# A soft mixture of experts behind two attentions: logits with slots on partitions, softmaxes in that layout, expert output splits first

### What is the reference?

```python
x = x + xattn(layernorm(x), ctx, ctx)        # 512 queries, 8192 keys, D = 512, then W, b
x = x + attn(layernorm(x))                   # 16 heads, causal, decayed
x = x + ffn(layernorm(x))

def ffn(x):                                  # E = 8 experts, 256 slots each, hidden 2048
    xn = rmsnorm(x, norm_gamma)
    sn = rmsnorm(slot_embeds, slot_norm_gamma)
    logits = einsum('bnd,esd->bnes', xn, sn)
    dispatch = softmax(logits, axis=1)                         # over the tokens
    combine = softmax(logits.reshape(b, n, e * s), axis=-1)    # over all 2048 slots
    slots = einsum('bnd,bnes->besd', xn, dispatch)
    h = gelu(einsum('besd,edh->besh', slots, w1) + b1)
    eo = (einsum('besh,ehd->besd', h, w2) + b2).reshape(b, e * s, D)
    return einsum('bmd,bnm->bnd', eo, combine)
```

### What was edited?

The embeddings are loaded a second time, already turned (`slot_turned`), and split without the norm; the norm's factor goes into the scale of the exponential and of the copy of the logits. The logits have slots on partitions. The dispatch softmax is taken along the free axis from PSUM, scaled by GpSimd and turned before its split; slots are split straight from PSUM. The combine softmax takes its maxima over tiles on VectorE and its sums on GpSimd and one matmul, and needs no turning. Loads of the expert weights start earlier. In the experts, the split of the expert output stands before the split of a weight chunk on ScalarE and VectorE.

```diff
-TURNS: all ("sn", t, bank) entries
...
+                if N_VAL + 12 <= n:
+                    i = n - N_VAL - 12
+                    sp.wait_ge(squares_ready, 4 * (i + 1))
+                    sp.dma_start(st_raw[i].rearrange("p c n -> p (c n)"), slot_turned[i]).then_inc(st_loaded[i], 16)
...
-            sp.wait_ge(slot_lo, 1)
+            sp.wait_ge(xn_lo, QT)
             load_second(0)
-            sp.wait_ge(slot_lo, 3)
-            sp.wait_ge(slot_mm, 4 * (MC - 1))
             for i in range(2, E * HC):
+                if i in (2, 3):
+                    sp.wait_ge(disp_turned, 4 * (i + 1))
                 load(N_EXP + i)
...
 # GpSimd
+            for s in range(ST):
+                pool.wait_ge(disp_inverted, s + 1)
+                nc.gpsimd.tensor_scalar(disp_tile(s), disp_tile(s), slot_rec[:, s:s + 1], SLOT_UP,
+                                        ALU.mult, ALU.mult).then_inc(disp_scaled, 1)
+            for p in range(PIECES_OF_ROWS):
+                add_rows(p)       # token_sums += each of two tiles of L
+            for p in range(2, PIECES_OF_ROWS):
+                rows_low(p)       # low part of two tiles of combine weights
...
 # ScalarE
-                    scale_slots(range(4 * (j - 12), 4 * (j - 11)))
+                    slots_turned_high(j - 12)
...
+            def logit_tile(s):
+                act.wait_ge(disp_biased, s + 1)
+                if s >= 8:
+                    act.wait_ge(disp_turned, 4 * (s // 4 - 1))
+                nc.scalar.activation(disp_tile(s), psum[:, s % 4, :], ACT.Exp, bias=slot_bias[:, s:s + 1],
+                                     scale=sq_rec[:, s:s + 1], accum_out=slot_sum[:, s:s + 1]).then_inc(disp_exp, 1)
+                nc.scalar.activation(L[:, s, :], psum[:, s % 4, :], ACT.Copy,
+                                     scale=sq_rec[:, s:s + 1]).then_inc(logit_kept, 1)
+            for k, (g, c) in enumerate(STEPS):
+                slots_high(g, c)
+                if g + 1 < MC:
+                    disp_high(g + 1, c)
+                if 0 <= k - FIRST_EXP < PIECES_OF_ROWS:
+                    combine_exp(k - FIRST_EXP)
+                if k >= FIRST_HIGH:
+                    combine_high(k - FIRST_HIGH)
...
                 hidden(i)
+                if hc == 1 and e:
+                    out_high(e - 1)
                 if i + 3 < E * HC:
                     hi_part(N_EXP + i + 3)
-                if hc == 1 and e:
-                    out_high(e - 1)
...
 # VectorE
+                if j == KC - 1:
+                    for i in range(3):
+                        slots_turned_low(i)
...
+            def slot_maxima(s):
+                dve.wait_ge(logit_mm, s + 1)
+                link(nc.vector.tensor_reduce(slot_max[:, s:s + 1], psum[:, s % 4, :], AX.X, ALU.max))
+                nc.vector.tensor_scalar(slot_bias[:, s:s + 1], slot_max[:, s:s + 1], sq_neg[:, s:s + 1], EXP_UP,
+                                        ALU.mult, ALU.add).then_inc(disp_biased, 1)
+            def disp_low(g, q):
+                dve.wait_ge(disp_hi, 4 * g + q + 1)
+                nc.vector.tensor_tensor(disp_16[g % 2][1][:, q, :], psum[:, 4 + q % 2, :],
+                                        disp_16[g % 2][0][:, q, :], ALU.subtract).then_inc(disp_lo, 1)
...
                 hidden_low(i)
-                if i + 3 < E * HC:
-                    lo_part(N_EXP + i + 3)
                 if hc == 0 and e:
                     keep_out(e - 1)
                 if hc == 1 and e:
                     out_low(e - 1)
+                if i + 3 < E * HC:
+                    lo_part(N_EXP + i + 3)
...
 # TensorE
+            for s in range(4):
+                logits(s, left)
             pe.wait_ge(proj_kept, 2 * QT)
             turn("xn", 2)
             turn("xn", 3)
+            wait_turned("xn", 3)
+            for s in range(4):
+                logits(s, right)
+            logits(4, whole); logits(5, whole); logits(6, whole)
+            turn_disp(0, 0)
+            ...
+            for c in range(DC):
+                slot_products(0, c)
+                turn_disp(1, c)
+            for s in range(12, ST):
+                logits(s, whole)
+            for k, (g, c) in enumerate(STEPS):
+                slot_products(g, c)      # waits for disp_lo 4 * (g + 1)
+                if k == 0:
+                    turn_token_maxima()
+                if k == 1:
+                    spread(4, row_max).then_inc(token_mm, 1)
+                if g + 1 < MC:
+                    turn_disp(g + 1, c)
-            turn_maxima, spread_maxima, dispatch_sums, turn_combine
```

More of the change, by code:

```diff
@@ L215, in program @@
         se_nat = view(S, 4, 16, F32, ST, 512)
+        st_raw = [view(S, 4 + 4 * i, 4, F32, DC, 512) for i in range(MC)]
         y_nat = view(S, 4, 4, F32, QT, H, HD)
@@ L311, in program @@
         xn_lo = sem("xn_lo")
+        st_loaded = [sem(f"st_loaded{i}") for i in range(MC)]
+        st_hi = sem("st_hi")
+        st_lo = sem("st_lo")
         logit_mm = sem("logit_mm")
         logit_kept = sem("logit_kept")
[L314 to L320, removed]
+        disp_biased = sem("disp_biased")
+        token_max_step = sem("token_max_step")
         disp_exp = sem("disp_exp")
+        disp_inverted = sem("disp_inverted")
+        disp_scaled = sem("disp_scaled")
+        disp_turned = sem("disp_turned")
         disp_hi = sem("disp_hi")
@@ L383, in program, with disp_tile, rows_piece @@
         halves = [range(0, QT // 2), range(QT // 2, QT)]
[L385 to L393, removed]
+        def disp_tile(s):
+            return disp[:, s % 8, :]
+        def rows_piece(p):
+            return L[:, 2 * p:2 * p + 2, :]
         @block.sync
@@ L508, in _, with add_rows, rows_low @@
                                         ALU.subtract).then_inc(head_lo, 1)
[L511 to L517, removed]
+            for s in range(ST):
+                pool.wait_ge(disp_inverted, s + 1)
+                nc.gpsimd.tensor_scalar(disp_tile(s), disp_tile(s), slot_rec[:, s:s + 1], SLOT_UP,
+                                        ALU.mult, ALU.mult).then_inc(disp_scaled, 1)
+            def add_rows(p):
+                pool.wait_ge(comb_exp, p + 1)
+                for s in (2 * p, 2 * p + 1):
+                    if s == 0:
+                        continue
+                    other = L[:, 0, :] if s == 1 else token_sums[:, :]
+                    if s > 1:
+                        pool.wait_ge(sums_step, s - 1)
+                    nc.gpsimd.tensor_tensor(token_sums[:, :], other, L[:, s, :], ALU.add).then_inc(sums_step, 1)
+            def rows_low(p):
+                pool.wait_ge(comb_hi, p + 1)
+                nc.gpsimd.tensor_tensor(comb_16[1][:, 2 * p:2 * p + 2, :], rows_piece(p),
+                                        comb_16[0][:, 2 * p:2 * p + 2, :], ALU.subtract).then_inc(comb_lo, 1)
+            for p in range(PIECES_OF_ROWS):
+                add_rows(p)
+            for p in range(2, PIECES_OF_ROWS):
+                rows_low(p)
         @block.scalar
@@ L589, in exponentials, with slots_turned_high @@
                 nc.scalar.activation(s, s, ACT.Exp, bias=exp_up[:, 0:1], scale=DOWN / D ** 0.5).then_inc(exp_done, 1)
[L591 to L596, removed]
+            def slots_turned_high(i):
+                act.wait_ge(st_loaded[i], 16)
+                act.wait_ge(p_lo, 10)
+                act.wait_ge(sum_kept, 1 + 10 * CT)
+                nc.scalar.activation(snT[0][:, :, 512 * i:512 * (i + 1)], st_raw[i], ACT.Copy,
+                                     scale=UP).then_inc(st_hi, 1)
             exponentials(1)
@@ L705, in _ @@
             norm_roots(1)
[L706 to L718, removed]
@@ L720, in disp_high, with tokens_high @@
-            def disp_high(g, half):
-                act.wait_ge(disp_exp, 2 * g + half + 1)
+            turn_hi("xn", 2, tT[0])
+            turn_hi("xn", 3, tT[0])
+            nc.scalar.activation(table[:, 1:2], exp_up[:, 0:1], ACT.Exp)
+            def tokens_high(t):
+                act.wait_ge(z_rows, t + 1)
+                act.wait_ge(factor_ready, t // 2 + 1)
+                nc.scalar.activation(xn_nat[0][:, t, :], nat[:, t, :], ACT.Copy,
+                                     scale=factor_up[:, t:t + 1]).then_inc(xn_hi, 1)
@@ L722, in disp_high @@
+            def disp_high(g, q):
+                act.wait_ge(disp_turned, 4 * g + q + 1)
                 if g >= 2:
                     act.wait_ge(slot_mm, 4 * (g - 1))
[L725 to L747, removed]
@@ new lines, in combine_exp, with combine_high @@
+            def combine_exp(p):
+                act.wait_ge(comb_shift, p + 1)
+                nc.scalar.activation(rows_piece(p), rows_piece(p), ACT.Exp, bias=exp_up[:, 0:1]).then_inc(comb_exp, 1)
+            def combine_high(p):
+                act.wait_ge(comb_exp, p + 1)
+                nc.scalar.activation(comb_16[0][:, 2 * p:2 * p + 2, :], rows_piece(p), ACT.Copy).then_inc(comb_hi, 1)
+            for s in range(4):
```

(174 more changed lines are left out.)

388 lines of the change are left out of this document (129 added, 259 removed), and 10 rows, old and new, of the table TURNS.

### What did one profiled run look like?

The page is one execution under the profiler, slowest core; times in us unless marked ns, Lnnn a source line. Parts: engine busy times, 40 slices in busy tenths (PEclk is TensorE's granted clock), DMA queues, the critical chain, the costliest instruction groups (busy, mean ns, idle before and its releaser), DMA issues.

```text
span 839.5 us, 12874 instructions; the slowest of 8 cores (828.7 to 839.5 us)
## 1 busy us (share of the span) xinstructions
PE 790.5 (94%) x5332; PEld 492.3 (59%) x5332; DVE 606.3 (72%) x679; ACT 463.9 (55%) x641; POOL 188.8 (22%) x94
## 2 busy tenths in 40 slices
PE   4999999989999998998988799999999999999997
PEld 3544444443444443457456655555688888888886
DVE  5877777779768877577599898988675746564662
ACT  3211111136556797635489745667586766686772
POOL 0000000008976666730057500004310000000000
PEclk9999999999999999999999999999999999999999
DMA  5522222223466222222840000001385367336600
GB/s 174 167 101 101 101 100 101 101 100 108 127 215 186 94 103 97 100 82 101 193 110 2 2 2 1 1 1 51 101 251 158 132 214 249 114 140 251 236 17 13
DMA packets 17626, 94.32 MB, mean 112 GB/s; under 512 B 2336, under 2 KB 2848, under 8 KB 7712
## 3 DMA queue, kind: packets, MB, share of 16 engines
q1 hardware_dynamic: 17568, 93.50, 34.0%
HBM read 89.04 MB, written 0.26 MB: 106 GB/s over the span
## 4 chain that ended last, share of the span: by engine, by line
PE 55%; DVE 16%; ACT 12%; DMA 8%; issue 5%; SPq 3%; DVEq 0%; ACTq 0%
PE psum L1398 17%; PE psum L1400 16%; PE psum L1399 16%; DMA raw<-in_first_stream 7%; DVE wlo L871 2%; SPq L458 2%; DVE A L871 2%; ACT whi L529 2%; ACT S L589 2%; ACT A L662 2%; DVE S L994 2%; ACT A L604 2%; DVE S L1333 2%; ACT A L529 2%; DVE A L999 1%
## 5 line engine op out<-in xcount | busy, mean ns | idle before, releaser
L529 ACT ACTIVATE whi<-raw 128x2048 f16<-128x2048 f32 x52 | 99.1, 1906 | 193.3 <-PE psum L1400 168.2
L494 POOL TENSOR_TENSOR run_sum<-run_sum,S 128x512 f32<-128x512 f32 x64 | 119.4, 1866 | 233.9 <-ACT S L569 191.0
L871 DVE SCALAR_TENSOR_TENSOR wlo<-raw,whi 128x2048 f16<-128x2048 f32 x51 | 121.5, 2383 | 52.2 <-ACT whi L529 52.2
L1398 PE MATMUL psum<-whi,A 128*128 128x512 f16 x288 | 110.4, 383 | 7.8 <-DVE A L999 5.1
L1399 PE MATMUL psum<-wlo,A 128*128 128x512 f16 x288 | 110.6, 384 | 0.0
L1400 PE MATMUL psum<-whi,A 128*128 128x512 f16 x288 | 110.4, 383 | 0.0
L1398 PE MATMUL psum<-A,whi 128*128 128x512 f16 (+1 forms) x272 | 100.7, 370 | 4.9 <-DVE wlo L910 4.9
L1399 PE MATMUL psum<-A,whi 128*128 128x512 f16 (+1 forms) x272 | 100.7, 370 | 0.0
L1400 PE MATMUL psum<-A,wlo 128*128 128x512 f16 (+1 forms) x272 | 100.6, 370 | 0.0
L1398 PE MATMUL psum<-S,whi 128*128 128x256 f16 (+1 forms) x304 | 85.3, 281 | 2.3 <-DVE S L901 2.3
L1399 PE MATMUL psum<-S,whi 128*128 128x256 f16 (+1 forms) x304 | 85.3, 281 | 0.0
(11 more groups left out here) (191 smaller groups left out, 1515.1 us busy)
## 6 DMA issues: line engine op xcount, KB each, us to landing
raw<-in_ctx_stream SPq DMA_DIRECT2D x32, 1024.0 KB, 5.9
raw<-in_first_stream SPq DMA_DIRECT2D x16, 1024.0 KB, 10.7
A<-in_first_stream SPq DMA_DIRECT2D x16, 1024.0 KB, 14.5
S<-in_second_stream SPq DMA_DIRECT2D x8, 1024.0 KB, 6.7
raw<-in_square_stream SPq DMA_DIRECT2D x5, 1024.0 KB, 5.8
S<-in_slot_embeds SPq DMA_DIRECT2D x4, 1024.0 KB, 9.8
S<-A SPq DMA_DIRECT2D x32, 128.0 KB, 2.3
A<-in_x SPq DMA_DIRECT2D x4, 256.0 KB, 4.7
```

The costliest lines, as they stand in the source:

```text
L494: nc.gpsimd.tensor_tensor(run_sum[:, :], run_sum[:, :], S[:, tile, :], ALU.add).then_inc(sum_kept, 1)
L529: nc.scalar.activation(flat(w[u][0]), raw[u], ACT.Copy, scale=1.0 if n == N_WQ else UP).then_inc(split_hi, 1)
L871: nc.vector.scalar_tensor_tensor(flat(w[u][1]), raw[u], UP, flat(w[u][0]), ALU.mult, ALU.subtract).then_inc(split_lo, 1)
L1398: nc.tensor.matmul(out_, lhs[0], rhs[0], start=start, stop=False)
```

### How long did it take before?

| | us |
|---|---|
| time, median of 3 runs (862.19 to 863.17) | 862.83 |
| span of the profiled execution, slowest core | 839.5 |
| TensorE busy | 790.5 (94%) |
| VectorE busy | 606.3 (72%) |
| ScalarE busy | 463.9 (55%) |
| GpSimd busy | 188.8 (22%) |

### Did it help?

New time over old: 1.0414, so slower.

The changed kernel takes 898.44 us (891.42 to 899.02, 6 runs) against 862.69 us (861.87 to 863.80, 6 runs): ratio 1.0414, 95% interval 1.0389 to 1.0439. It is 36 us slower.

The account below looks back on a forecast made before the run. TensorE was taken to bound the kernel where the change acts; 5 us net before the experts plus 4 us in them made 9 us off 862.8, so 854 us, expected range 847 to 862.

Parts of the forecast that it names:

- TensorE is hardly idle here, so an instruction taken off its queue shortens the run.: From the last layer norm to the experts, removed TensorE instructions save time unless a new wait fills the gap; 5 us net.
- some 15 us of instructions: Last layer norm to experts: dispatch-sum matmuls, most small column-maxima matmuls and embedding transposes leave TensorE; about 15 us gross.
- 4 us of waits at two group borders: Dispatch weights: after a group's last transpose an eviction and a subtraction delay the slot products; about 2 us per border.
- 3 us for the second pair of token tiles: First logits: they want all tokens after only four half tiles, so TensorE waits for these tiles; about 3 us lost.
- 3 us of other load: ScalarE, VectorE and GpSimd carry more per logit tile, and three embedding low parts precede the attention output; 3 us lost.
- The rival that was named, GpSimd slowing VectorE: Logit tiles: VectorE takes 3.5 us instead of some 2.6, 14 us lost, ending at 868 us; chance of slower 0.13.
- Splitting the expert output first returns 4 us.: Experts: splitting the output ahead of the weights returns about 4 of 5.7 us that combine products waited for its low half.
- the 5 us net between the layer norm and the experts: That stretch: TensorE instructions removed, less the new waits and the added load on other engines; about 5 us gained.

### Why was the prediction wrong?

The prediction was 9 us faster, 854 us; measured was 36 us slower.

**The main cause is TensorE's granted clock**, the share of its full speed that the chip allows it. In the changed kernel it stands at 0.81 over three stretches of about 160 us, in the timed runs of the kernel before, on two of three chips, mostly over one. On one chip the changed kernel took 897.8 us and the kernel before 861.8 us. With three low parts of the embeddings made earlier on VectorE, and GpSimd's low parts of the combine weights held back, the changed kernel took 862.4 us on that chip, with not one of 24 pairs of cores at the clock of three stretches (0.89), where 14 of 20 were. Two pairs were at that of two stretches. That those two placements together bring the second and third stretch is shown by this; which of the two brings which isn't, since each alone ran only on a chip that gave almost no 0.81. How much of the 36 us is clock can be read from cores that escaped: in the same runs of the changed kernel, pairs without a stretch ended at 837 to 843 us, and those with three at 894 to 897 us (one pair at 887 and 888). Three stretches cost some 54 us there, one costs the kernel before some 22 us (837.5 to 860 us). The difference is 32 us, and with the 4 us that the change costs at full clock (below) it makes the 36.

**Why these placements matter is not settled.** Beside each stands a gap that the kernel before does not have. Before the attention output VectorE spends 6.7 us on the three low parts (L998 below), and TensorE, without the embedding transposes that it used to do there, waits 3.2 us for the scaled output (L1035) and restarts at 0.50:

```profile
381.36 6.68 DVE L998 SCALAR_TENSOR_TENSOR S<-S 128x2048 f16<-128x2048 f32 x3
387.96 0.17 DVE L1032 RECIPROCAL rcol<-psum 128x4 f32<-128x4 f32 x1
388.17 2.73 DVE L1035 TENSOR_SCALAR A<-psum,rcol 128x512 f32<-128x512 f32 x4
```

(This is the timeline of VectorE in the changed kernel.) At the start of the experts TensorE waits 4.7 us. But the gaps are not the reason by themselves. Such gaps, put into the kernel before, cost 14.5 us and brought no further stretch at 0.81 in three of five executions. In one execution of the changed kernel a pair began its third stretch at 588 us, with TensorE at 0.99 to 1.00 since 560 us, and the next pair had the gap of the experts and the fall to 0.50 and no third stretch. And the kernel with both placements changed still waits 3.2 us at 402 us and 2.6 us at 651 us on one of its cores and restarts at 0.50 both times, with 1.00 behind it. So the rule by which 0.81 is granted stays open. The rows of the pair that began at 588 us (core 0):

```profile
585.00:588.00 3.00, 3.00 (x16) 1.37 (x14) 1.07 (x3) 1.08 (x3) 0.00 (x0) 1.00 0.00 0
589.00:640.00 51.00, 47.72 (x204) 22.90 (x202) 28.21 (x42) 24.66 (x38) 22.04 (x15) 0.81 0.13 42
```

**"TensorE is hardly idle here, so an instruction taken off its queue shortens the run."** The prediction took some 15 us of instructions off between the layer norm and the experts and allowed 10 us for what comes: 4 us of waits at two group borders (the dispatch weights are turned in four groups of four tiles), 3 us for the second pair of token tiles and 3 us of other load (more work per logit tile, and three low parts of the embeddings ahead of the attention output). To see this stretch at full clock, take the changed kernel with the three low parts made earlier, on the chip that gave almost no 0.81. From 485 us to the first GELU, at 608 us, with which the experts begin, TensorE was busy for 110.3 us, where the kernel before was busy for 120.8 us up to its first GELU at 607 us (core 2 of each). Its waits were 12.9 us, where the kernel before waited some 2 us. So 10.5 us went and 10.7 us of waits came, and nothing was gained: the first GELU ran at 607 to 612 us on the eight cores, and at 607 to 611 us in the kernel before. That the busy time fell by less than 15 us is in part the clock: from 500 to 560 us it was 0.94 on average, against 1.00 before, which makes some 4 us (an estimate, 6% of 60 us).

Of the waits, 3.5 us stood at the two borders (foretold: 4) and 1.6 us at the second pair of tokens (foretold: 3). Not foretold one by one were 2.0 us for the first pair of tokens, 2.9 us in the first group, whose third turned tile waits for the low part of its first, which VectorE makes behind its work on the logit tiles, 1.4 us for the low part of a slot tile, and 0.9 us for the token maxima (a like wait of 0.8 us stood in the kernel before). Without that edit the changed kernel has the 3.2 us before the attention output on top.

**The rival that was named, GpSimd slowing VectorE, is real, but at another place.** A logit tile slowed little: its maxima took 684 ns, its low part 682 ns, and the running maximum over tiles 801 ns where one of the kernel before took 687 ns. At the start of the experts, beside GpSimd's low parts, two operations of VectorE took some 4 us more than alone, and that is most of the 4.7 us gap. The timelines of VectorE and then of GpSimd there, changed kernel:

```profile
638.53 3.24 DVE L865 SCALAR_TENSOR_TENSOR A<-A 128x2048 f16<-128x2048 f32 x1 [1.53 <-ACT A L550]
641.70 4.21 DVE L1306 SCALAR_TENSOR_TENSOR S<-S 128x2048 f16<-128x2048 f32 x1
645.84 3.14 DVE L1314 SCALAR_TENSOR_TENSOR S<-S 128x1024 f16<-128x1024 f32 x1
...
653.03 1.21 DVE L1314 SCALAR_TENSOR_TENSOR S<-S 128x1024 f16<-128x1024 f32 x1
```

```profile
639.58 11.38 POOL L532 TENSOR_TENSOR S<-S 128x1024 f16<-128x1024 f32 x3
```

The same kind of low part (L1314) took 3.14 us beside GpSimd and 1.21 us without; that of the second weights took 4.21 us here (L1306) and 2.4 us in the kernel before. The Trainium skill says this in "SBUF — State Buffer", section "SBUF: two separate sides": VectorE with two operands in SBUF and a GpSimd instruction that reads SBUF lock one pair of ports against each other for a whole instruction. The trace agrees: each of the two operations took 1.9 us more beside GpSimd than without. But taking GpSimd away there does not close the gap. With its low parts held back the two took 2.28 and 1.21 us, and TensorE still waited 3.9 us, some 15 us further on: ScalarE then waited 6.9 us for a weight chunk, whose load was issued at 613.6 us instead of 607.1 us as in the kernel before.

**"Splitting the expert output first returns 4 us."** The mechanism was right and the size too small: alone the new order took 7.9 us off (855.8 against 863.7 us). The term counted 4 of the 5.7 us of waiting on the profiled core. But from the first GELU to the last combine product the kernel before took 217.0 to 217.5 us on the four cores without that wait and 224.3 to 226.0 us on the four with it, and with the new order all eight took 217.0 us.

In the changed kernel this gain did not show: there the same way took 225.0 us on a core at clock 1.00, 8 us more than with the new order alone. Of these, 4.7 us are the gap at the start of the experts and 1.0 us a second wait for the same kind of low part; TensorE also restarts from the gap at 0.50, and some 2 us are left for that (what the restart costs was not measured by itself).

So at full clock the change costs some 4 us: on one chip, with the changed kernel as it is, the slower cores of pairs without a stretch ended at 840 to 843 us, and those of the kernel before at 835 to 840 us. That is in place of the 9 us gained that were forecast, and the clock adds the rest.

**The step that failed** is one that isn't in the sum: that TensorE's clock would be the same before and after. The term was put at nothing, and the clock made some 32 of the 36 us. The only profile of before showed 0.99. But its span of 839.5 us beside a time of 862.8 us was a sign that the timed executions were other than the profiled one, and it was explained away. Two terms of the sum failed beside it, and would have made the forecast wrong at any clock: the 5 us net between the layer norm and the experts came to nothing, and the 4 us in the experts were taken back by a gap at their start, for which the sum has no term.

### What carries over to other kernels?

Compare the profiled execution's span with the median time before anything else; where they differ by 23 us and other runs show 2 us outside of the span, the trace isn't of the case that is timed. A placement whose own price is 3 to 5 us can cost 20 us more by the clock, so put such placements back, one by one and together, before the rest of a change is blamed, and do it on a chip that shows the loss. A gap in TensorE beside a stretch of low clock is a suspect and not yet the cause: put the same gap into the kernel before. When work moves to GpSimd, look for the operations of VectorE with two SBUF operands that will stand beside it.

### What did the runs show of the hardware?

- The granted clock has a level of 0.81, between 1.00 (2.4 GHz) and 0.50 (1.2 GHz). In the changed kernel it held for about 160 us each time: 196 to 357 us, 399 to 558 us and 656 to 818 us on core 7. At 399 and 656 us it came 3 to 5 us after TensorE had returned from 0.50 to 1.00, but on another pair it came at 588 us with no such fall before it, and several returns from 0.50 had no 0.81 behind them. It ended while TensorE was fully busy, and it came for pairs of cores (0 and 1, 2 and 3, ...), not for a die as a whole: in one execution cores 0 and 1 had a clock of 0.986 and cores 2 and 3 one of 0.888. The Trainium skill, "TensorE: Matmul & The Clock Gate", section "Seeing it yourself", tells of a limiter that takes a whole die to 13/16 (0.81) and holds it while the load lasts. The level agrees; the whole die and the load do not, by these runs.
- How often it comes differed between three chips, one session on each. The kernel before took 840.8 us on one, with 0.81 in 5 of 22 executions, and 861.8 and 863.7 us on two others.
- Each stretch costs 20 us or so: from 837.5 to 860 us for one in the kernel before, from 841 to 895 us for three in the changed one.
